# W chunk 0 in two halves, 13 warm-up products, and another order of two loads and of two VectorE operations

## What was changed

Four edits. W chunk 0 is loaded in two halves of 256 columns, the first ahead of x chunk 0, the second behind it; the high parts, the low parts and the products of chunk 0 follow in halves, so that four products of high by high on one x chunk become two, then two low by high, two high by low, and the same for the other half. The load of the routing weights `wr` moves from ScalarE's queue to SyncE's, behind x chunk 1. `WARM` goes from 15 to 13. On VectorE `gated_low(1)` (the operation that writes `hg_lo` of tile 1) goes ahead of `decay_arguments(0)` (the one that writes `dec_in`). The number of matmuls behind the warm-up is the same.

```diff
--- before.py
+++ after.py
@@ -24,7 +24,7 @@
 SPLIT = 4097.0
 TWO_PI = 6.283185307179586
 FAR = -3.0e38
-WARM = 15
+WARM = 13
 SLOTS = 8
 HALF = P // 2
 SPREAD = 16
@@ -116,6 +116,7 @@
         s_wr, s_a, s_b, s_par, s_con, s_ids, s_len, s_dd, s_kz, s_kw, s_kr, s_y = (
             sem(n) for n in ("s_wr", "s_a", "s_b", "s_par", "s_con", "s_ids", "s_len", "s_dd", "s_kz", "s_kw", "s_kr", "s_y"))
         s_x0 = [sem(f"s_x0_{k}") for k in range(KB)]
+        s_w0b = sem("s_w0b")
         s_w = [sem(f"s_w_{k}") for k in range(KB)]
         s_x = [None] + [sem(f"s_x_tile{t}") for t in range(1, TILES)]
         s_g = [sem(f"s_g{q}") for q in range(SLOTS)]
@@ -150,8 +151,15 @@
         @block.sync
         def _(sp):
             for k in range(KB):
+                if k == 0:
+                    sp.dma_start(w_f[:, 0, 0:L // 2], wt[:, 0, 0:L // 2]).then_inc(s_w[0], 16)
+                    sp.dma_start(x[:, 0, 0], xt[0][:, 0]).then_inc(s_x0[0], 16)
+                    sp.dma_start(w_f[:, 0, L // 2:L], wt[:, 0, L // 2:L]).then_inc(s_w0b, 16)
+                    continue
                 sp.dma_start(w_f[:, k], wt[:, k]).then_inc(s_w[k], 16)
                 sp.dma_start(x[:, 0, k], xt[0][:, k]).then_inc(s_x0[k], 16)
+                if k == 1:
+                    sp.dma_start(wr_s[:], wr).then_inc(s_wr, 16)
             sp.dma_start(a_f[:], at).then_inc(s_a, 16)
             sp.dma_start(con_s[:], con).then_inc(s_con, 16)
             sp.dma_start(ids_i[:], ids).then_inc(s_ids, 16)
@@ -292,7 +300,6 @@
         @block.scalar
         def _(act):
             S = nc.scalar
-            act.dma_start(wr_s[:], wr).then_inc(s_wr, 16)
             act.wait_ge(s_zero, 1)
             S.activation(cs[0:1, 0, 0:1], zeros[0:1, 0:1], ACT.Exp)
 
@@ -368,6 +375,11 @@
                     act.wait_ge(s_x0[k], 16)
                     high_part(0, k)
                 act.wait_ge(s_wi, k + 1)
+                if k == 0:
+                    S.activation(w_hi[:, 0, 0:L // 2], w_f[:, 0, 0:L // 2], ACT.Copy).then_inc(s_w_hi, 1)
+                    act.wait_ge(s_w0b, 16)
+                    S.activation(w_hi[:, 0, L // 2:L], w_f[:, 0, L // 2:L], ACT.Copy).then_inc(s_w_hi, 1)
+                    continue
                 S.activation(w_hi[:, k], w_f[:, k], ACT.Copy).then_inc(s_w_hi, 1)
             act.wait_ge(s_a, 16)
             S.activation(a_hi[:], a_f[:], ACT.Copy).then_inc(s_a_hi, 1)
@@ -435,8 +447,10 @@
 
             def w_low(k):
 
-                dve.wait_ge(s_w_hi, k + 1)
-                V.tensor_tensor(w_lo[:, k], w_f[:, k], w_hi[:, k].bitcast(F32), ALU.subtract).then_inc(s_w_lo, 1)
+                for i, c in enumerate((slice(0, L // 2), slice(L // 2, L)) if k == 0 else (slice(0, L),)):
+                    dve.wait_ge(s_w_hi, i + 1 if k == 0 else k + 2)
+                    V.tensor_tensor(w_lo[:, k, c], w_f[:, k, c], w_hi[:, k, c].bitcast(F32), ALU.subtract)\
+                     .then_inc(s_w_lo, 1)
 
             def best(logits, top, sel, nj):
 
@@ -585,8 +599,8 @@
             gated(1)
             step(V.tensor_tensor(em1[:], p_, s_, ALU.mult))
             step(V.scalar_tensor_tensor(em1[:], s_, -1.0, em1[:], ALU.add, ALU.add))
+            gated_low(1)
             decay_arguments(0)
-            gated_low(1)
             for k in range(KB):
                 low_part(2, k)
             dve.wait_ge(s_theta, 1)
@@ -679,16 +693,19 @@
 
             def first_linear(k):
 
-                for o in range(KB):
-                    pe.wait_ge(s_x_hi, k + 1)
-                    pe.wait_ge(s_w_hi, k + 1)
-                    T.matmul(bank[o][:], w_hi[:, k, P * o:P * (o + 1)], x_hi[:, 0, k], start=(k == 0), stop=False)
-                for o in range(KB):
-                    pe.wait_ge(s_x_lo, k + 1)
-                    T.matmul(bank[o][:], w_hi[:, k, P * o:P * (o + 1)], x_lo[:, 0, k], start=False, stop=False)
-                for o in range(KB):
-                    pe.wait_ge(s_w_lo, k + 1)
-                    T.matmul(bank[o][:], w_lo[:, k, P * o:P * (o + 1)], x_hi[:, 0, k], start=False, stop=False)
+                for i, blocks in enumerate(((0, 1), (2, 3)) if k == 0 else (range(KB),)):
+                    parts_of_w = i + 1 if k == 0 else k + 2
+                    for o in blocks:
+                        pe.wait_ge(s_x_hi, k + 1)
+                        pe.wait_ge(s_w_hi, parts_of_w)
+                        T.matmul(bank[o][:], w_hi[:, k, P * o:P * (o + 1)], x_hi[:, 0, k],
+                                 start=(k == 0), stop=False)
+                    for o in blocks:
+                        pe.wait_ge(s_x_lo, k + 1)
+                        T.matmul(bank[o][:], w_hi[:, k, P * o:P * (o + 1)], x_lo[:, 0, k], start=False, stop=False)
+                    for o in blocks:
+                        pe.wait_ge(s_w_lo, parts_of_w)
+                        T.matmul(bank[o][:], w_lo[:, k, P * o:P * (o + 1)], x_hi[:, 0, k], start=False, stop=False)
 
             def linear(t, blocks):
```

## The program it belongs to

```python
def reference(x, ids, length_b, W, Wr, A, B, log_dt, C, log_A_real, A_imag, D):   # x: 64 x 32 x 512
    base = einsum("btd,od->bto", x, W)                       # W: 512 x 512
    logits = einsum("btd,ed->bte", x, Wr) + 5.0 * one_hot(ids, 8)[:, None]
    topw, topi = top_k(logits, 2)
    gates = sum(one_hot(topi, 8) * softmax(topw)[..., None], axis=-2)
    h = einsum("btd,erd->bter", x, A)                        # 8 experts of rank 16
    x = x + base + 2.0 * einsum("bter,bte,eor->bto", h, gates, B)
    # a state-space kernel K (32 x 512) from log_dt, C, log_A_real, A_imag, 64 modes each
    dtA = (-exp(log_A_real) + 1j * A_imag) * exp(log_dt)[:, None]
    K = 2 * real(einsum("hn,hnl->hl", C * (exp(dtA) - 1) / A_complex, exp(dtA[..., None] * arange(512))))
    y = causal_convolution(x, K) + x * D[:, None]            # along the 512, for each of the 32 rows
    return x + y * (arange(512) < length_b[:, None])[:, None]
```

## Where the time went without the edit

| what | value |
|---|---|
| time, median of 3 runs | 121.47 us (121.25 to 121.65) |
| profiled execution: its own time | 121.19 us |
| profiled execution: span of the records | 118.8 us |
| TensorE matmul busy | 114.1 us (96%) |
| VectorE, ScalarE, GpSimd busy | 66.8, 37.7, 16.4 us |
| TensorE's waits with a releaser | 1.6 us for `ident` at the start, 0.5 us for `hg_lo` ahead of L712 |
| W chunks, x chunks of tile 0: issue to landing, median | 5.8 us, 6.1 us |
| granted TensorE clock, mean | 1.00 |

### Profiler output for the unedited kernel

One profiled execution on the slowest core, in us unless ns is written; L12 is line 12 of the kernel. 1 busy time (PEld: TensorE's weight loads), 2 busy tenths in 40 slices (PEclk: granted clock), 3 DMA queues, 4 the chain that ended last, 5 costly groups with the idle time before them and its releaser, 6 DMA issues.

```text
span 118.8 us, 2570 instructions
## 1 busy us (share of the span) xinstructions
PE 114.1 (96%) x1050; PEld 94.3 (79%) x1050; DVE 66.8 (56%) x168; ACT 37.7 (32%) x62; POOL 16.4 (14%) x55
## 2 busy tenths in 40 slices
PE   4999999999999989999999999999999999999991
PEld 4988788888888868888788888877888888888880
DVE  0086837898988899949599823400332432422442
ACT  5063803532933228990227096034000000000000
POOL 4124000300688860000000000000000000000000
DMA  2899997000000000000005599992628999999424
GB/s 71 198 351 277 416 427 303 9 6 3 0 0 0 0 0 6 3 0 0 2 9 221 152 237 342 314 308 75 226 86 237 308 350 347 328 371 366 183 106 161
DMA packets 10699, 20.20 MB, mean 170 GB/s; under 512 B 2176, under 2 KB 2976, under 8 KB 10272
## 3 DMA queue, kind: packets, MB, share of 16 engines
q1 hardware_dynamic: 10544, 19.98, 51.2%
q10 hardware_dynamic: 144, 0.07, 0.2%
HBM read 15.76 MB, written 5.59 MB: 180 GB/s over the span
## 4 chain that ended last, share of the span: by engine, by line
PE 79%; DVE 15%; issue 2%; ACT 1%; POOL 1%; DVEq 0%; POOLq 0%
PE cv L747 29%; PE bank L698 6%; PE bank L700 6%; PE bank L701 6%; PE cv L754 5%; PE bank L685 3%; PE bank L688 3%; PE bank L691 3%; PE bank L712 3%; PE bank L714 2%; PE bank L713 2%; PE ps_h L659 2%; PE ps_h L662 2%; DVE tmp L426 2%; PE ps_h L665 2%
## 5 line engine op out<-in xcount | busy, mean ns | idle before, releaser
L747 PE MATMUL cv<-x,g 128*64 128x256 f32 (+1 forms) x496 | 34.1, 300 | 0.0
L747 PEld LDWEIGHTS cv<-x,g 128*64 128x64 f32 x496 | 28.3, 137 | 6.0 <-ACT x L348 0.4
L538 DVE COPY_PREDICATED x<-mask,cv 128x512 f32<-128x512 int32 (+1 forms) x16 | 11.5, 721 | 25.6 <-PE cv L747 25.6
L698 PE MATMUL bank<-x_hi,w_hi 128*128 128x512 f32 x48 | 19.0, 396 | 0.0
L701 PE MATMUL bank<-x_lo,w_hi 128*128 128x512 f32 x48 | 18.7, 390 | 0.0
L700 PE MATMUL bank<-x_hi,w_lo 128*128 128x512 f32 x48 | 18.7, 389 | 0.0
L348 ACT ACTIVATE x<-bank 128x512 f32<-128x512 f32 x16 | 9.6, 599 | 16.9 <-PE bank L714 15.7
L433 DVE TENSOR_TENSOR x_lo<-x,x_hi 128x512 fp32r<-128x512 f32 x16 | 10.5, 688 | 1.6 <-ACT x_hi L301 1.6
L701 PEld LDWEIGHTS bank<-x_lo,w_hi 128*128 128x128 f32 x48 | 9.0, 188 | 1.9
L698 PEld LDWEIGHTS bank<-x_hi,w_hi 128*128 128x128 f32 x48 | 9.0, 188 | 1.8
L700 PEld LDWEIGHTS bank<-x_hi,w_lo 128*128 128x128 f32 x48 | 9.0, 188 | 1.8
(11 more groups left out here) (167 smaller groups left out, 136.3 us busy)
## 6 DMA issues: line engine op xcount, KB each, us to landing
g<-shifts SPq DMA_DIRECT2D x32, 256.0 KB, 5.5
y<-x SPq DMA_DIRECT2D x15, 256.0 KB, 5.5
x<-xt SPq DMA_DIRECT2D x3, 1024.0 KB, 9.6
shifts<-kpad SPq DMA_DIRECT2D x2, 640.0 KB, 3.9
w_f<-wt SPq DMA_DIRECT2D x4, 256.0 KB, 5.8
x<-xt SPq DMA_DIRECT2D x4, 256.0 KB, 6.1
a_f<-at SPq DMA_DIRECT2D x1, 256.0 KB, 7.1
b_f<-bt SPq DMA_DIRECT2D x1, 256.0 KB, 4.8
```

What stands on the lines that cost most here:

```text
L538: V.copy_predicated(o, m_, c).then_inc(s_sel, 1)
L698: T.matmul(bank[o][:], w_hi[:, k, P * o:P * (o + 1)], x_hi[:, t % 2, k], start=(k == 0), stop=False)
L747: last = T.matmul(acc[c0:c0 + HALF, i, lo:o1], g[:, q % SLOTS, h % 2, P * d + c0:P * d + c0 + HALF], x1(t)[:, h % ROWS, lo - d:o1 - d], st ...
```

## On the chip

The edit saved 0.63% of the run time.

Over 22 runs each, the changed kernel takes 120.86 us (120.16 to 121.41) and the kernel before 121.62 us (120.98 to 122.37). The ratio is 0.9937, 95% interval 0.9919 to 0.9955: 0.76 us faster, by the interval 0.55 to 0.99 us.

What follows compares the result with a forecast made beforehand. The prediction took TensorE to bound the kernel, busy for 114.1 of 118.8 us. Its terms, 0.35 us at the front and 0.5 us at tile 1, sum to 0.85 us: 121.47 becomes 120.6 us, range 120.2 to 121.2.

Steps and rivals of the forecast that it cites:

- the step as forecast: Tile 1: hg_lo moved ahead of dec_in ends at 42.95, before TensorE arrives at 43.23; the 0.5 us wait goes.
- The price of the two warm-up products: Start of the kernel: the two dropped products are late ones, four records of about 0.1 us, saving 0.4 us.
- the forecast's term for the front: Start of the kernel: fewer warm-up products, with first operands there early enough, gain 0.3 to 0.4 us, summed as 0.35.
- Later chunks have 0.5 us of slack or more.: Chunks after the first of x and W: their operands have at least 0.5 us to spare.
- The forecast's way to a slower time: Tile 0: extra transfer and halved rows delay W and x, TensorE stalls some 0.4 us per chunk: about 122.2 us; slower 0.04.

Runs made afterwards that it cites:

- the front alone: The changed kernel with the decay arguments ahead of hg_lo again, as in the kernel before: 121.54 us, ratio 1.0001 against the kernel before.

## Looking back

### Why the prediction was right, and where a step of it failed

**The main cause.** The larger part of the 0.76 us is the wait of TensorE for `hg_lo` of tile 1, the low part of the gated low-rank values. All four traces with the old order on VectorE have it (0.5, 0.5, 0.5 and 0.6 us), the four with the new order have none of it and no other wait near it. Three pairs of kernels differ in this order alone. The new order gave 0.27 us on the kernel before (0.6 faster to 0.1 slower), 0.60 us beside 13 warm-up products with the old loads (ratios 0.9983 and 0.9934), and 0.78 us beside all the other edits (1.0001 and 0.9937). The last two are differences of two ratios and uncertain by some 0.4 us; the mean of the three is 0.55 us, near the 0.5 us of the traces. That the time is saved by making `hg_lo` first, since `dec_in` has no reader for some 3 us, was the step as forecast, with 0.5 us as its term.

**The moment at which TensorE reaches full speed.** It came at 4.5, 4.9, 5.0, 5.5, 5.5, 5.9, 6.9 and 6.9 us in the eight traces, with 26 or 30 warm-up records that all began at 1.65 us. That moves one execution against another by up to 1.1 us (24 slow records instead of 13, each 0.1 us longer), more than the change does: for the changed kernel alone the runs lie between 120.16 and 121.41 us. A single pair of traces was therefore 0.3 us apart where the medians were 0.76 us apart. The Trainium skill says in "TensorE: Matmul & The Clock Gate", section "What's actually happening", that the number of slow matmuls varies between runs of one kernel, depending on where in its rhythm the clock gate stands at the kernel's start. The traces agree as far as they go: 13 to 24 slow records, with the same first start, over seven kernels; the only two traces of one kernel, the changed one, both have 24.

Could the change itself bring the step later? Not by the smaller number of products: in all eight traces the records start at the same times within 0.01 us until the earliest step, and the step comes before the last of them. For the loads it stays open: the four traces with W chunk 0 in two halves have the step at 6.2 us in the mean, the four with one load at 5.1 us, and each group spreads over 1 us or more.

**The price of the two warm-up products.** The forecast took them at the late spacing, 0.1 us for each of four records, 0.4 us, and not at the mean of 0.73 us. This holds whenever the step comes while TensorE is fed: what comes before the step is done at half speed in any case, and the four records save 4 x 0.112 = 0.45 us of full-speed work. Three pairs of kernels differ in these two products alone: 13 products were 0.21 us faster on the kernel before (0.5 faster to 0.1 slower), 0.53 us beside the new order (ratios 0.9978 and 0.9934) and 0.24 us beside the new loads (1.0021 and 1.0001), the last two uncertain by 0.4 to 0.5 us. What the whole change gave beyond the 0.5 us of `hg_lo` is 0.26 us, so the forecast's term for the front, 0.35 us, was probably somewhat too large.

**The total does not test this term.** With the 0.5 us of `hg_lo` alone the sum would have been 120.97 us, inside the forecast's range of 120.2 to 121.2 us as well. That the total came so near is in part luck.

**A smaller slip.** The forecast had TensorE want its first operands near 6.65 us after the 0.4 us were taken off. The first real product of the kernel before started at 6.85 us, and 0.4 us less is 6.45 us; 6.65 us comes out only from the end of the last warm-up record (7.10 us), which overlaps that product. So the old `w_hi` and `x_hi` (6.69 and 6.63 us) would have been 0.2 us late and not just in time. With the halves they were ready by 5.73 us, and the slip had no effect on the sum.

**The step that failed: "Later chunks have 0.5 us of slack or more."** By this the forecast took it that, with TensorE earlier at chunk 0, W and x of the next chunks would still be there in time. It was read from the loads of before: there `w_hi` of chunk 1 was ready at 8.73 us and first used at 9.69 us. But the change puts one more transfer ahead of chunk 1. The table has what the traces show in us, four with either kind of load; a landing is taken as the start of the first operation on the chunk, the other value is the end of ScalarE's copy.

| | x chunk 0 landed | w_hi of chunk 1 ready |
|---|---|---|
| W chunk 0 in one load | 6.20, 6.51, 6.00, 6.36 (mean 6.27) | 8.73, 9.09, 8.86, 9.13 (mean 8.95) |
| W chunk 0 in two halves | 5.30, 5.49, 5.46, 5.76 (mean 5.50) | 9.05, 9.83, 9.69, 9.76 (mean 9.58) |

The products of chunk 0 take 2.85 us from their first to the first of chunk 1. With the old loads they can't start before x_hi is made, 0.47 us after the landing, so in the mean chunk 1 can't start before 6.27 + 0.47 + 2.85 = 9.59 us. With the halves this sum is 8.82 us, but w_hi of chunk 1 is ready only at 9.58 us in the mean. The limit has moved from one chunk to the next and stands where it stood. With 13 warm-up products TensorE wants chunk 1 ahead of 9.6 us whenever the step to full speed comes early; with the halves and 13 products it then waited 0.7 us for chunk 1 (one trace, step at 5.0 us), with the old loads 0.4 us (15 products, 4.5 us) and 0.5 us (13 products, 4.9 us) for chunk 0. So the front's gain is had only in part, and the loads have no share in it that can be measured: the changed kernel with its old loads took 120.90 us, with the new ones 120.81 us; the loads alone, on the kernel before, took 121.74 against 121.51 us; and beside 13 products they made the ratio 1.0001 out of 0.9983.

**The other side.** The forecast's way to a slower time was TensorE stalling in each chunk of tile 0 because of the extra transfer. In the traces such a stall appears at chunk 1 only, and in the one where TensorE was early; there it took away the 0.7 us gained at chunk 0 and 0.3 us more. That the loads add time is not shown: alone they were between 0.1 us faster and 0.6 us slower.

**What stays open.** The front's share is known only as 0.26 us less or more: the front alone measured 0.0 us (0.3 faster to 0.3 slower), the same edits on top of the new order 0.5 us by the ratios 0.9937 and 0.9978. Taken alone, order and front add up to 0.26 us, and together they gave 0.76 us; with intervals of 0.3 us either way on each, that is just within the noise of two gains that add. Which part of the late landing of x chunk 1 is the issue slot (0.47 us later) and which the transfers beside it was not tried, nor was the moved load of the routing weights by itself. One more order was not tried: ScalarE copies `x_hi` of chunk 1 first and `w_hi` behind it, although W chunk 1 was ready for its copy 0.2 to 0.7 us before x chunk 1 landed in all four traces with the halves (7.67 and 7.90 us in the changed kernel, 7.91 and 8.61 us in its second trace). With the two exchanged both would be there 0.1 to 0.5 us earlier, an estimate from these times and the 0.54 us from the start of one copy to the next; what `x_lo`, which VectorE makes from `x_hi`, would lose by it was not measured.

### What to carry to other kernels

When the operation that another engine waits for stands behind one with no near reader, exchange them: this cost nothing and gave most of the gain. Before a first load is split, work out when the second chunk's operands will be there; a limit that is removed at the first chunk is worth only what the second chunk leaves. A time that holds TensorE's step to full speed needs many runs: one pair of traces can mislead by more than the change.

### What the runs showed of the hardware

- With the same first start (1.65 us), TensorE went from 0.213 to 0.112 us per warm-up record at moments between 4.5 and 6.9 us, while the clock column read 1.00 before and behind the step (windows of the kernel before, the changed kernel and three others). The spacing of the records shows the step, the column does not.
- One more transfer of 128 KB in SyncE's queue moved the issue of x chunk 1 by 0.47 us, and its w_hi was ready 0.63 us later in the mean of four traces each. With half of W chunk 0 ahead of it instead of the whole, and the 64 KB of routing weights moved from beside it to behind x chunk 1, x chunk 0 came in 0.77 us earlier.
- Transfers of 256 KB of `g` had medians of 5.5 to 6.1 us in the eight traces and single ones of up to 7.3 to 9.5 us. Only one of them held TensorE up, by 0.4 us in the convolution: it took 7.5 us, and was issued later (99.58 us) than in any other trace (96.3 to 99.3 us).
